# Second edge pass: the loader's queue stores the sums, from words of unit and slot, and VectorE makes the product with y fourth

### What is the reference?

```python
h = silu(edge_scalars @ (Wfc1 / sqrt(16)))        # edges x 64
w0, w1, w2, w3 = split(h @ (Wfc2 / sqrt(64)))     # 64, 64, 32, 32 columns
e0, e1 = f0[edge_src], f1[edge_src]               # gathered rows, 64 and 32 x 3
sh0, sh1 = y[:, :1], y[:, 1:4]                    # y = edge_attr_4
mid0 = w0 * e0 * sh0
mid1 = w3 * einsum('eum,em->eu', e1, sh1) / sqrt(3)
mid2 = w1[:, :, None] * e0[:, :, None] * sh1[:, None, :]
mid3 = w2[:, :, None] * e1 * sh0[:, :, None]
sums = segment_sum(each of mid0..mid3, edge_dst)  # 384 columns for each target
```

### What does the change do?

SyncE's queue takes over the store of the sums. In a round of four steps it reads four words of `both_row` at once, and for each step loads `rbf`, `y` and `dst` of step s and then stores the sums of step s-4. The load of `y` now waits for the fourth product of the step that used its slot, and VectorE makes the product of `we` with `y`, which was the eighth, fourth. ScalarE neither reads slots nor stores.

```diff
 def row(ap):
 
     return ap.partition_broadcast(P)
+
+
+def numbers(nc, engine, row, at, high, low=0):
+
+    _, values = nc.values_load_multi_w_load_instructions(
+        row[0:1, bass.ds(at, RING)], engines=[engine], min_val=low, max_val=high,
+        skip_runtime_bounds_check_because="the staircase makes the row from sorted targets within these bounds")
+    return values
 
 
 def staircase_steps(units, blocks):
...
                              "landed"))
         issued = sem("issued")
         near = sem("near")
-        PRODUCT = 8
+        PRODUCT, LAST_Y = 8, 4
 
         def rounds(engine, body, size=steps):
             for r in range(RING):
...
             sp.wait_ge(parted, 5)
             stack_weight(sp, parts_1, stack_1, stacked)
 
-            def unit_of(s):
-                return sp.value_load(unit_row[0:1, bass.ds(s, 1)], min_val=0, max_val=groups - 1)
-
-            def body(s, r, i):
-                unit = unit_of(s)
+            last_slot = sums_d.shape[0] - 1
+
+            def store(s, r, slot):
+                sp.wait_ge(added, s + 1)
+                sp.dma_start(sums_d[slot], acc[:, r, :]).then_inc(stored[r], 16)
+
+            def load(s, r, unit):
                 at = sp.snap(unit * GROUP)
                 wait(sp, hid, s - (RING - 1))
                 sp.dma_start(rbf[:, r, :], rbf_d[:, bass.ds(at, GROUP)]).then_inc(rbf_in[r], 16)
-                wait(sp, product, (s - (RING - 1)) * PRODUCT)
+                wait(sp, product, (s - RING) * PRODUCT + LAST_Y)
                 sp.dma_start(y[:, r], y_d[unit]).then_inc(attrs_in[r], 16)
                 wait(sp, near, (s - (RING - 1)) * 2)
                 sp.dma_start(dst[:, r, :], idx_d[unit][:, T:2 * T]).then_inc(attrs_in[r], 16)
 
-            rounds(sp, body)
+            def round_of(s):
+                words = numbers(nc, ENGINE.SP, both_row, s - RING, (groups - 1) * PACK + last_slot)
+                for r in range(RING):
+                    load(s + r, r, sp.snap(words[r] // PACK))
+                    store(s + r - RING, r, nc.s_assert_within(
+                        sp.snap(words[r] % PACK), 0, last_slot,
+                        skip_runtime_bounds_check_because="the staircase packs slots within these bounds"))
+
+            first_units = numbers(nc, ENGINE.SP, unit_row, 0, groups - 1)
+            for s in range(RING):
+                load(s, s, first_units[s])
+            round_of(RING)
+            with sp.Fori(2, steps // RING) as i:
+                round_of(i * RING)
+            last_slots = numbers(nc, ENGINE.SP, slot_row, steps - RING, last_slot)
+            for r in range(RING):
+                store(steps - RING + r, r, last_slots[r])
+            for r in range(RING):
+                sp.wait_ge(stored[r], 16 * (steps // RING))
 
         @block.gpsimd
         def _(pool):
...
                 act.wait_ge(near, s * 2 + 2)
                 nc.scalar.activation(onehot[:, r], apart[:, r % 2], ACT.Relu, bias=1.0, scale=-1.0).then_inc(hot, 1)
 
-            def store(s, r, i):
-                if not present(s):
-                    return
-                slot = act.value_load(slot_row[0:1, bass.ds(s, 1)], min_val=0, max_val=sums_d.shape[0] - 1)
-                act.wait_ge(added, s + 1)
-                act.dma_start(sums_d[slot], acc[:, r, :]).then_inc(stored[r], 16)
-
             def body(s, r, i):
                 take_weights(s + AHEAD, *ahead(r, i, AHEAD))
                 activate(s + AHEAD + 1, *ahead(r, i, AHEAD + 1))
                 hots(s + 2, *ahead(r, i, 2))
-                store(s - 3, (r - 3) % RING, None)
 
             activate(0, 0, 0)
             for s in range(AHEAD):
...
             for s in range(2):
                 hots(s, s, 0)
             rounds(act, body)
-            for s in range(steps - 3, steps):
-                store(s, s % RING, None)
-            for r in range(RING):
-                act.wait_ge(stored[r], 16 * (steps // RING))
 
         @block.vector
         def _(dve):
...
                 dve.wait_ge(product, k_ey)
                 k_dot = d.up(plus(dot[:], ey[:, :, 0, :], ey[:, :, 1, :]))
                 wait(dve, multiplied, s - (RING - 1))
+                dve.wait_ge(product, k_we)
+                d.up(mult(vectors[:, :, :, 0:CS], bc(we[:], 2, 3), bc(yx, 3, CS)))
+                assert d.n == LAST_Y
                 d.up(mult(q[:, r, :, 0:CS], w[:, :, 0:CS], e0))
                 dve.wait_ge(product, k_dot)
                 k_dot = d.up(plus(dot[:], dot[:], ey[:, :, 2, :]))
...
                 between()
                 dve.wait_ge(product, k_dot)
                 d.up(mult(q[:, r, :, CS:MID], w[:, :, W3:W3 + CV], dot[:]))
-                dve.wait_ge(product, k_we)
-                d.up(mult(vectors[:, :, :, 0:CS], bc(we[:], 2, 3), bc(yx, 3, CS)))
                 assert d.n == PRODUCT
 
             def add(s, r, i):
```

More of the change, by code:

```diff
@@ L63 @@
 AX = mybir.AxisListType.X
+ENGINE = mybir.EngineType
 def wait(engine, sem, value):
@@ L1665, in _, with edges1 @@
             complete(chunks - 1, 1)
-def edges1(nc, idx_d, y_d, rbf_d, table, unit_row, slot_row, b128, keep, until_row, sources, sources_in, w1, iota, sums_d):
+def edges1(nc, idx_d, y_d, rbf_d, table, unit_row, slot_row, b128, keep, until_row, both_row, sources, sources_in, w1, iota, sums_d):
     steps = b128.shape[1]
@@ L2180, in message_passing @@
         middle(nc, xn, sums0, factor, table1, resid, idx, sources, sources_in, w, w1, ident)
-        edges1(nc, idx, harmonics, basis, table1, *rows, until_row, sources, sources_in, w1, iota, sums1)
+        edges1(nc, idx, harmonics, basis, table1, *rows, until_row, both_row, sources, sources_in, w1, iota, sums1)
         final(nc, sums1, factor, resid, out, w1, ident)
```

### What does the profiler show before the change?

One profiled execution on the slowest core, in us unless ns is written; L12 is line 12 of the kernel. 1 busy time (PEld: TensorE's weight loads), 2 busy tenths in 40 slices (PEclk: granted clock), 3 DMA queues, 4 the chain that ended last, 5 costly groups with the idle time before them and its releaser, 6 DMA issues. The chain is left out here.

```text
span 8690.5 us, 204711 instructions
## 1 busy us (share of the span) xinstructions
PE 7182.7 (83%) x44896; PEld 5453.3 (63%) x44897; DVE 7106.1 (82%) x17675; ACT 5194.2 (60%) x15601; POOL 5377.9 (62%) x5220
## 2 busy tenths in 40 slices
PE   0868888888888888888887577788878888888889
PEld 0447777777777777777776466665444444444459
DVE  2459999999999999999998666656777788888865
ACT  3236666666666666666665011125777778888863
POOL 0047777777777777777775365521777777666630
PEclk9989999999999999999999799978999999999985
DMA  5334443433433333333333477774444444444444
GB/s 237 95 69 104 103 105 103 105 104 103 105 104 105 104 105 104 103 105 103 105 104 78 136 205 198 187 128 120 117 118 121 123 124 126 119 118 116 115 110 136
DMA packets 1029301, 1036.53 MB, mean 119 GB/s; under 512 B 434718, under 2 KB 846238, under 8 KB 1028126
## 3 DMA queue, kind: packets, MB, share of 16 engines
q0 software_dynamic: 225792, 385.65, 19.7%
q1 hardware_dynamic: 498672, 373.76, 15.9%
q10 hardware_dynamic: 304784, 276.49, 9.6%
HBM read 685.76 MB, written 349.49 MB: 119 GB/s over the span
## 5 line engine op out<-in xcount | busy, mean ns | idle before, releaser
L1780 POOL DMA_INDIRECT f_e<-table,f_src x1568 | 1600.0, 1020 | 538.8 <-issue 428.3
L692 POOL DMA_INDIRECT e_g_src<-table_src,e_idx x1568 | 1606.8, 1025 | 505.1 <-issue 477.5
L692 POOL DMA_INDIRECT e_g_dst<-table_dst,e_idx x1568 | 1609.0, 1026 | 477.7 <-issue 377.2
L1833 PE MATMUL f_ps_a<-f_q,f_onehot 128*128 128x384 f32 x3936 | 1436.4, 509 | 93.5 <-DVE f_q L1918 91.1
L1833 PEld LDWEIGHTS f_ps_a<-f_q,f_onehot 128*128 128x128 f32 x3936 | 723.0, 193 | 568.7 <-DVE f_q L1918 107.7
L1322 PE MATMUL r_ps<-r_h,r_onehot 128*128 x3936 | 692.2, 319 | 210.7 <-DVE r_onehot L1286 75.6
L1268 POOL TENSOR_TENSOR r_h<-r_h,logits 128x656 f32<-128x656 f32 x392 | 502.6, 1286 | 536.4 <-DMA r_h<-edge_values 535.5
L816 ACT ACTIVATE e_m1t<-e_ps_t 128x512 f32<-128x512 f32 (+1 forms) x1176 | 657.5, 592 | 292.2 <-PE e_ps_t L729 268.5
L1866 ACT ACTIVATE f_wy<-f_ps_w,f_y 128x96 f32<-128x96 f32 x1968 | 508.2, 341 | 464.5 <-DVE f_q L1918 132.1
L1322 PEld LDWEIGHTS r_ps<-r_h,r_onehot 128*128 128x128 f32 x3936 | 575.2, 193 | 327.8 <-issue 327.5
L729 PE MATMUL e_ps_t<-ident,e_m1v 128*128 128x128 f32 x3136 | 516.0, 287 | 248.5 <-ACT e_m1t L816 121.6
(11 more groups left out here) (271 smaller groups left out, 18733.5 us busy)
## 6 DMA issues: line engine op xcount, KB each, us to landing
edge_values<-e_h ACTq DMA_DIRECT2D x392, 330.0 KB
r_h<-edge_values SPq DMA_DIRECT2D x392, 330.0 KB, 4.0
sums<-f_acc ACTq DMA_DIRECT2D x492, 192.0 KB
f_rbf<-basis SPq DMA_DIRECT2D x492, 96.0 KB
sums<-r_acc ACTq DMA_DIRECT2D x492, 82.5 KB, 3.4
basis<-b_part SPq DMA_DIRECT2D x48, 784.0 KB, 6.7
e_rbf<-basis SPq DMA_DIRECT2D x392, 96.0 KB
e_g_src<-table_src,e_idx POOLq DMA_INDIRECT x1568
```

Source lines behind the costliest of these rows:

```text
L692: pool.indirect_dma_start(out=into[:, r, t, :], out_offset=None, in_=table, in_offset=bass.IndirectOffsetOnAxis(ap=idx[:, r, c:c + 1], axi ...
L1780: pool.indirect_dma_start(out=rows_of_units[:, place * T + t, :], out_offset=None, in_=table, in_offset=bass.IndirectOffsetOnAxis(ap=src[: ...
L1833: last = nc.tensor.matmul(ps_a[slot][:, 0:ACC1], onehot[:, r, t, :], q[:, r, t, :], start=t == 0, stop=t == T - 1)
```

### What were the times without the change?

| what | value |
|---|---|
| median of three runs | 8699.94 us (8651.82 to 8717.5) |
| profiled execution, its own time | 8692.27 us |
| its span | 8690.5 us |
| TensorE matmul busy | 7182.7 us (83%) |
| VectorE busy | 7106.1 us (82%) |
| ScalarE busy | 5194.2 us (60%) |
| GpSimd busy | 5377.9 us (62%) |
| stores of the sums, second pass | 492 of 192.0 KB, on ScalarE's queue |
| loads of `rbf`, second pass | 492 of 96.0 KB, on SyncE's queue |

### What was expected?

A step-to-step chain through SyncE's queue bounds the second edge pass: 0.59 + 3.08 + 0.23 + 2.85 + 0.60 = 7.35, plus 0.35, 7.7 us. (7.7 - 4.66) x 492 = 1,496 on 8,700 gives about 10,190 us, range 9,650 to 11,000.

### Faster or slower?

New time over old: 1.2452, so slower.

| | before | after |
|---|---|---|
| median of ten runs (us) | 8687.95 (8651.82 to 8740.42) | 10817.75 (10784.03 to 10844.88) |
| ratio to before, 95% interval | | 1.2452 (1.2415 to 1.2489) |
| profiled execution, own time (us) | 8692.27 | 10849.25 |
| its span (us) | 8690.5 | 10847.5 |
| second edge pass, first to last addition (us) | 8425.5 - 6081.9 = 2343.6 | 10582.9 - 6068.1 = 4514.8 |

What follows compares the result with a forecast made beforehand.

Steps and rivals of the forecast that it cites:

- the circle: Second edge pass: addition of s-5, store, load of rbf for s, hidden layer of s, sums of s-4, addition of s-4.
- five links: Measured: addition to store 0.83, to load of rbf 0.92, to hidden layer 2.29, to sums 0.32, to addition 4.91 us.
- 0.59 us of issue: SyncE's queue: time to issue the store after the addition, taken as from y to dst before the change.
- the chain: Second edge pass, the same loop as the circle, closing from one step to the next: 7.35 us by rows, 7.7 with extras.
- The product with y: VectorE's earlier product of we and y: claimed to free y sooner, with y not in the chain; no size given.
- 7.7 us a step: Second edge pass: forecast step time, 7.35 us by rows plus an estimated 0.35, against 4.66 before the change.
- the sums: 2.85 us: TensorE, second edge pass: time of the sums of a step before its addition, 2.85 us from rows before the change.
- the falling clock: TensorE: its clock may fall with the idle time; named as a reason for the range, with no size of its own.
- The way from the load of `rbf` to the hidden layer: Second edge pass: from SyncE's issue of the rbf load to TensorE's hidden layer, 3.08 us.
- already just in time: Before the change: claimed the load of rbf released TensorE 3.08 us after its issue, with no time to spare.
- hand-overs and words: Second edge pass: two hand-overs between engines and reading words once in four steps, an estimated 0.35 us a step.
- The other side: SyncE's queue passes stores early enough not to hold the hidden layer; ScalarE's freed time gives about 8,580 us; faster, chance 0.06.

### Why was the prediction right, and what it mis-sized?

**The cause.** The change was forecast to lose because the store, now in SyncE's queue, stands ahead of the next step's loads, and so joins two things: the addition of one step and the load for a hidden layer that TensorE makes just ahead of the next sums. That is the main cause of the measured loss (10,818 against 8,688 us). With the store issued one load later, everything else of the change in place, the kernel took 8,555 us; with the store left in place and TensorE's hidden layer moved behind the sums, 8,646 us. Each opens the circle at one point, and each takes the whole loss away. With the circle closed, its five links add up to 9.27 us, the measured step.

**The work in the queue.** The forecast counted the store as 0.59 us of issue in the chain, and not as a load that fills the queue. The run with the later store bears that out: the same transfers in the same queue, and 1.4% faster than before. In the kernel after the queue waits for the addition in 2,452 of 3,500 us; it is not full, it is held.

**The product with y.** The forecast set it outside the chain. With the product put back to the eighth place the kernel took 10,742 us, 1.238 of before against 1.245 for the whole change; its place is worth at most about 1.4 of the 24.5 points, and possibly nothing.

**The size.** Forecast were 7.7 us a step and 10,190 us; measured were 9.27 us and 10,818 us, within the range of 9,650 to 11,000. The term that was mis-sized is the sums: 2.85 us, taken from the kernel before, where the granted clock was 1.00 (7000 to 8300 us). In the kernel after TensorE is without work for 3.4 us of each step (3,500 - 2,233 us in 377 steps), the clock of the pass is 0.75, and from the start of the sums to the addition it takes 4.91 us, against 3.08 at full clock. The forecast named the falling clock as a risk of its range, and left it out of the likely case. With ten idle matmuls a step to keep TensorE at work, the clock was 1.00, the step 7.33 us and the time 9,940 us: without the fall of the clock the forecast would have been 250 us too high. The range of the forecast holds both times; its likely value was right for neither.

**Two smaller errors cancelled in part.** The way from the load of `rbf` to the hidden layer was put at 3.08 us, from a step before the change; it took 2.29 (2.26 with the clock at 1.00), and the landings of this load that the profile gives come 1.9 to 2.2 us after the issue. The page "DMA: Bandwidth & Descriptors" of the Trainium skill, section "Anatomy of one DMA — SWDGE (gpsimd) path", gives a fixed part of about 2.0 us for a transfer on GpSimd's path; the 1.9 to 2.2 us of this 96 KB load on SyncE's queue are close to it. The forecast took its step for the rule and called the load "already just in time". It was the exception: of the 279 steps before the change from 7000 to 8300 us it is the only one in which the hidden layer is noted as waiting for this load, 0.2 us, and the middle one starts its hidden layer 6.2 us after the issue. The load had time to spare there before the change, and the chain does not rest on that reading. On the other side, hand-overs and words were put at 0.35 us beyond the issue of the store, an estimate for which no row was named, and took 0.78 at full clock: 0.23 from the end of the addition to the store, 0.32 more from the store to the load (words read once in four steps among it), 0.23 from the end of the sums to the addition. Together the two left the chain at 7.7 us where 7.33 were measured at full clock, and hid a part of what the clock cost.

**The other side.** The way to a faster kernel was given as 8,580 us, if the queue passed the stores in time. The run with the later store is that case, at 8,555 us, and ScalarE's idle time in front of the weights fell there from 0.90 to 0.46 us a step. That the gain comes from ScalarE is not shown. The product's place is a second candidate, and a third is in the traces: before, VectorE sat idle ahead of 98 of 279 additions until an earlier store had landed, 72.9 us from 7000 to 8300 us, and with the later store no such wait is noted. How much each gave was not tried.

### What carries over to other kernels?

Before moving a transfer to another engine's queue, write down what it waits for and what stands behind it in that queue: a wait for the last result of a step, ahead of the loads for a later step, ties the two together, however idle the queue is. Follow such a tie once around through every engine's own order of work; if it comes back one step later, the sum of its latencies is the step (here 9.27 us in place of 4.66), and one more step of distance (the store behind the next load) halves what it demands. When an estimate leaves TensorE idle for a large part of each step, price its work at the lower clock as well.

### What did the hardware show that was not expected?

TensorE's granted clock did not settle at a level in the slowed pass, it went between the two, 1.2 and 2.4 GHz, from step to step, with the lower one falling on the work that followed a gap. The kernel after in stretches of 2 us (busy TensorE first, granted clock third from the end):

```profile
8000.00:8002.00 2.00, 0.25 (x3) 0.13 (x3) 1.88 (x4) 0.00 (x0) 1.70 (x2) 1.00 0.59 138
8002.00:8004.00 2.00, 2.00 (x7) 1.20 (x6) 0.00 (x0) 1.85 (x7) 1.39 (x3) 0.79 0.20 48
8004.00:8006.00 2.00, 2.00 (x4) 0.67 (x2) 0.00 (x0) 0.63 (x1) 1.47 (x2) 0.50 0.30 75
8006.00:8008.00 2.00, 1.32 (x9) 0.77 (x8) 0.81 (x2) 0.55 (x3) 1.61 (x2) 0.85 0.29 75
8008.00:8010.00 2.00, 0.00 (x0) 0.00 (x0) 1.83 (x4) 0.86 (x4) 1.24 (x2) 1.00 0.63 201
8010.00:8012.00 2.00, 1.70 (x4) 0.97 (x5) 1.14 (x4) 1.20 (x5) 0.00 (x0) 0.50 0.20 43
8012.00:8014.00 2.00, 2.00 (x5) 1.08 (x4) 0.00 (x0) 1.27 (x4) 0.00 (x0) 0.65 0.00 0
8014.00:8016.00 2.00, 1.71 (x11) 0.82 (x9) 0.82 (x2) 0.17 (x1) 0.00 (x0) 1.00 0.00 0
```

After about 3.7 us without work (up to 8001.75) the clock is still 1.00; it falls to 0.50 while the sums run, and is back at 1.00 when TensorE is idle again; in the next step it is back a little earlier, with the last of the work. So a mean of 0.75 over the pass cost more than a mean suggests: the 8 matmuls of the sums took 2.85 to 5.49 us, 4.7 on average, where 2.85 is their time at full clock and 2.85/0.75 would be 3.8. Ten further matmuls in the idle time (2.50 us of work in a step) brought the clock to 1.00 over the pass and made the kernel about 878 us faster with more work in it. The Trainium skill, page "TensorE: Matmul & The Clock Gate", section "HAM oscillation — how this bites in real kernels", describes an engine that falls to half its clock again and again because it waits for transfers between groups of matmuls; this trace agrees, with 0.75 in the pass against 1.00 when fed.
